# Order of the x1 row loads and the gathers of LoRA's A on one DMA queue, in layer 1 of a two-layer kernel

**Profiler page.** One profiled execution on the slowest core, in us unless ns is written; L12 is line 12 of the kernel. 1 busy time (PEld: TensorE's weight loads), 2 busy tenths in 40 slices (PEclk: granted clock), 3 DMA queues, 4 the chain that ended last, 5 costly groups with the idle time before them and its releaser, 6 DMA issues.

```text
span 1310.2 us, 22551 instructions
## 1 busy us (share of the span) xinstructions
PE 1073.7 (82%) x7798; PEld 745.7 (57%) x7798; DVE 564.9 (43%) x1259; ACT 253.6 (19%) x684; POOL 306.7 (23%) x261
## 2 busy tenths in 40 slices
PE   0006888989878888869999999899995558999998
PEld 0004555655555555534444444699994447777776
DVE  5984778777787777811010222522100102212211
ACT  3292111212212112210000000322213211100000
POOL 6641343333333333323322343100000000000000
PEclk9997999999999899979999999899997778999999
DMA  5123456654555544354433331464113331142231
GB/s 114 52 84 107 117 149 175 186 150 132 144 170 179 155 141 132 117 198 150 140 127 101 109 113 65 97 116 46 17 63 95 85 96 60 42 139 96 85 109 49
DMA packets 172726, 147.43 MB, mean 113 GB/s; under 512 B 108701, under 2 KB 136861, under 8 KB 172552
## 3 DMA queue, kind: packets, MB, share of 16 engines
q1 hardware_dynamic: 159352, 119.47, 32.8%
q0 software_dynamic: 7472, 26.88, 6.0%
q10 hardware_dynamic: 5856, 0.44, 0.3%
HBM read 115.17 MB, written 31.58 MB: 112 GB/s over the span
## 4 chain that ended last, share of the span: by engine, by line
PE 64%; DMA 11%; SPq 8%; DVE 7%; issue 4%; ACT 3%; ACTq 1%; DVEq 0%; POOL 0%; POOLq 0%
PE ps L983 24%; PE ps L953 18%; DMA ruv<-k_pad 7%; PE ps L859 7%; PE ps L875 6%; SPq L352 3%; PE ps L1020 3%; SPq L341 3%; PE ps L1076 2%; DMA act<-x_rows 2%; DVE act L1289 2%; DMA sorted_rows<-act,slot 1%; PE ps L939 1%; ACT w L643 1%; ACT w L650 1%
## 5 line engine op out<-in xcount | busy, mean ns | idle before, releaser
L859 PEld LDWEIGHTS ps<-ruv,act 128*128 128x128 bf16 x3072 | 190.1, 100 | 141.4 <-issue 70.5
L859 PE MATMUL ps<-ruv,act 128*128 128x136 bf16 x3072 | 220.7, 228 | 38.4 <-ACT w L666 38.2
L1255 DVE COPY_PREDICATED ps<-w,ps 128x384 f32<-128x384 uint8 (+7 forms) x768 | 211.9, 325 | 85.5 <-PE ps L859 76.6
L953 PE MATMUL ps<-w,act 128*128 x544 | 238.1, 595 | 0.9 <-ACT act L708 0.8
L983 PE MATMUL ps<-mt,xs 128*128 128x512 f32 x768 | 184.3, 399 | 0.0
L875 PE MATMUL ps<-ruv,w 128*32 128x512 f32 (+3 forms) x1536 | 156.3, 502 | 30.1 <-DMA ruv<-k_pad 27.4
L540 POOL TENSOR_TENSOR ruv<-w,cst 128x408 bf16<-128x408 bf16 x128 | 118.4, 948 | 261.7 <-PE ps L859 197.1
L953 PEld LDWEIGHTS ps<-w,act 128*128 128x128 f32 x544 | 102.5, 191 | 123.7 <-issue 123.7
L983 PEld LDWEIGHTS ps<-mt,xs 128*128 128x128 f32 x768 | 144.7, 189 | 36.5 <-issue 7.4
L983 PE MATMUL ps<-w2t,xs 128*128 128x356 f32 (+1 forms) x864 | 143.0, 328 | 3.3 <-DVE w2t L1352 3.3
L983 PEld LDWEIGHTS ps<-w2t,xs 128*128 128x128 f32 x864 | 142.7, 191 | 3.6 <-issue 3.6
(11 more groups left out here) (200 smaller groups left out, 844.0 us busy)
## 6 DMA issues: line engine op xcount, KB each, us to landing
ruv<-k_pad SPq DMA_DIRECT2D x128, 256.0 KB, 5.3
act<-code_lo SPq DMA_DIRECT2D x128, 128.0 KB
act<-x_rows SPq DMA_DIRECT2D x32, 512.0 KB, 3.9
ruv<-sorted_rows SPq DMA_DIRECT2D x17, 520.0 KB, 3.5
w<-in_x SPq DMA_DIRECT2D x64, 128.0 KB, 5.3
out_rows<-act SPq DMA_DIRECT2D x16, 512.0 KB, 2.9
w<-in_L_ffn_W SPq DMA_DIRECT2D x8, 512.0 KB, 4.6
w<-in_L_cond_W SPq DMA_DIRECT2D x8, 512.0 KB, 4.7
```

The costliest lines, as they stand in the source:

```text
L859: mm = pe.matmul(ps[:, 2 + 2 * j + g, at:at + A17 * 8], oh[pr % 2][:, g, k * P:k * P + P], lb[pr % 2][:, g, part].rearrange("p o a -> p (o ...
L953: mm = pe.matmul(ps[:, bank, :], y_t[j % 2][:, k], w01[:, bass.ds(kind * (KC * L) + (L * k + TC * half), TC)], start=(k == 0), stop=(k == ...
L1255: ve.copy_predicated(rows[:, :, :, 0:w], m.unsqueeze(3).broadcast_to([P, 2, 8 * (end - first), w]), rows[:, :, :, w:2 * w]).then_inc(mux[s ...
```

**Timings so far.**

| | us |
|---|---|
| median of 3 runs | 1308.97 (1302.68 to 1309.72) |
| the profiled execution | 1312.11, span 1310.2 |
| TensorE (PE) busy | 1073.7 (82% of the span) |
| VectorE, GpSimd, ScalarE busy | 564.9, 306.7, 253.6 |
| chain that ended last, by engine | PE 64%, DMA 11%, SP queue 8%, DVE 7% |
| of which DMA `act<-x_rows`, the row loads | 2% |
| idle before L1008, the transposes of x1 | 46.5, of it 45.1 ended by DMA `act<-x_rows` |

**Computes.**

```python
x = x + L0_ffn(L0_cond(x, lengths), ...)          # layer 0: S4 convolution, then a 4/8-bit dequantised linear
x = x + L1_ffn(L1_cond(x, lora_ids), ...)         # layer 1
# x is (32, 64, 1024) float32: 2048 tokens, 64 to a sequence
def L1_cond(X):
    inter = einsum('bwr,bsw->bsr', lora_A[ids], X)             # A: (64, 1024, 16), one row per sequence
    return einsum('bsd,od->bso', X, W) + b + 2.0 * einsum('bsr,bwr->bsw', inter, lora_B[ids])
def L1_ffn(x):
    H = x @ W.T + b ;  z = x @ A                               # A: (1024, 32)
    weights = soft top-2 gate of H[:, 1::2, :8] and z[:, 1::2], scaled by two global maxima
    return H + ((z * (weights @ LiMEs)) @ Bmat) * 0.5
```

**Change tried.** In the loop over units 2 to 7 the load of a unit's second row tile (2v + 1) is issued before the four gathers of the unit instead of after them. The first row tile, all waits, buffers and transfers, and the other engines' programs are as they were.

```diff
-            x1_row_tile(3)
-            for v in range(2, 8):
-                x1_row_tile(2 * v)
-                lora_in(v)
-                x1_row_tile(2 * v + 1)
+            for t in range(3, NT):
+                x1_row_tile(t)
+                if t % 2 and t >= 5:
+                    lora_in(t // 2)
             sp.wait_ge(wb_out, 64)
```

**Predicted.** TensorE's idle waits for row loads bound the stage: six units at 15.4 us, 92.3 together, would take about 46, saving 46 (33 at a low clock). Taking 43 off 1308.97 gave 1266 us, range 1256 to 1279.

**After the run.** The edit saved 2.9% of the run time.

| | before | after |
|---|---|---|
| median, us | 1309.35 (4 runs, 1302.68 to 1310.64) | 1270.59 (4 runs, 1265.15 to 1274.04) |
| ratio | | 0.971, 95% interval 0.966 to 0.976 |
| profiled execution: time, span | 1312.11, 1310.2 | 1265.15, 1263.1 |
| the stage: first transposes of x1 to first gate product | 983.78 to 1095.77 | 977.53 to 1047.15 |

The kernel became 38.8 us faster by the medians. From here on "the stage" is the stretch in the last line.

What follows compares the result with a forecast made beforehand.

Steps and rivals of the forecast that it cites:

- The second row load sits behind gathers that wait for a product; moved ahead of them it lands in time: Layer 1's x1 transposes: seven row-load waits, 45.1 us together; issuing the load before the gathers removes six of them.
- The gathers take 4.16 us of the queue: In a unit, the queue issues four gathers of A for 4.16 us before the second row load goes out.
- A unit takes 7.6 us afterwards, six of them 46: Two transposes of 1.09, product 3.69, about 1.7 for the rest: 7.6 a unit instead of 15.4; six take about 46.
- the queue's loop over two units: Gathers 4.16, row issues 1.05, landing 4.0, transposes 1.1, product 3.7: 14.0 or 7.0 a unit, so it nearly binds.
- 1.7 us a unit: Estimate for the small products and ScalarE's copies between, within the 7.6 us a unit afterwards.
- 43 us instead of 46: Saving taken off 1308.97 us, between 46 for six units and 33 if the clock stays low.
- a clock that might stay low: If TensorE's clock stays low in the stage, a unit is nearer 9.8 us and the saving 33 us.
- The lower clock behind the idle time goes too: Second tile's transposes took 1.97 us after 7.01 us idle, the first's 1.09; afterwards both are counted at 1.09.
- The way to the other side: gathers and loads in flight together slow each other until the product waits for A: Each product waits for A as long as transposes waited for rows; stays at about 1309 us; chance of same 0.03.

**Why the prediction was right: a wait and 4.9 us of issue were in line ahead of every second load.**

The main cause. Before the change, six of the eight units ran through this line: the product of an earlier unit ends; the queue then reads four ids and issues four gathers, 4.9 us; then the second row tile is loaded, 3.6 us to landing; then TensorE goes on. Of these 8.5 us TensorE had work for 1.5 (small products and the first tile's transposes) and stood idle for about 7 a unit. In the stage, from the first transposes of x1 to the first gate product, this line was nearly the whole loss: with the load moved ahead of the gathers but still made to wait for the same product, the stage took 72.9 us, against 112.0 before and 69.6 after the change, so taking the 4.9 us of queue work out of the line gave 39.1 us where the whole change gave 42.4 (about 29 of the 39 are six times 4.9, about 8 are shorter busy time at a higher granted clock). Nor do the gathers cost much by themselves: left ahead of the load but waiting for the product of one unit earlier (and landing in a part of SBUF that nobody reads, so that units 2 to 7 multiplied by the A of units 0 and 1) they left a stage of 64.2 us. It is their order that cost: long issue work that may begin only at an event on the critical path, ahead of a load that the path needs next.

Point by point:

- *The second row load sits behind gathers that wait for a product; moved ahead of them it lands in time.* Right. TensorE's waits for row loads in the stage fell from 45.1 us in seven to 7.7 us in three.
- *The gathers take 4.16 us of the queue.* Mis-sized: this counts from the first issue. The reading of the first id precedes it, and from the product's end to the load's issue it is 4.9 us.
- *A unit takes 7.6 us afterwards, six of them 46.* Too low: the six units took 51.3 us, 8.55 each, 6.77 of them busy and 1.79 idle. The 7.6 itself holds for a unit that no queue holds up: with every wait for a product taken out of the loop (and the gathers landing where nobody reads) six units took 44.9 us, 7.5 each. The step that failed is the queue's loop over two units (gathers, the load of the next unit's first tile, transposes, product), put at 14.0 us and so taken as not binding. The chain of the kernel after runs through that loop twice:

```profile
987.73 0.45 SPq L382
...
992.47 4.56 DMA act<-x_rows
997.08 0.67 PE ps L1007 x4
997.77 0.61 ACT act L767
...
998.51 1.83 PE ps L1007 x8
1000.35 4.36 PE ps L1019 x16
...
1021.97 0.28 SPq L382
...
1026.53 5.62 DMA act<-x_rows
1032.20 3.38 PE ps L1007 x16
1035.57 3.82 PE ps L1019 x16
```

  From the end of one product to the end of the second after it these are 17.0 and 17.4 us. The largest term missing is the transposes: the prediction counted one tile, 1.1 us, but both tiles of the unit stand between the landing and the product, 3.3 and 3.4 us, part of it at a low clock (granted 0.74 and 0.58). The gathers took 4.7 and 4.6 us instead of 4.16, the products 4.4 and 3.8 instead of 3.7; issue and landing of the load, 4.6 and 5.6, lie around the 5.05 that it counted. So the loop did bind, and in front of each of these transposes TensorE waited 3 us for the load: 6.1 of the 10.7 us idle in the six units, put at nothing in the sum. The rest is mostly ScalarE's copies, 4.6 us, for which the sum had allowed as part of 1.7 us a unit. The prediction took 43 us instead of 46 for another reason, a clock that might stay low (its 9.8 us a unit for that case are not worked out); that this covered the loop is luck. The stage gave 42.4, the medians 38.8.
- *The lower clock behind the idle time goes too.* Right for the most part, and it is about a fourth of the stage's gain: the same 288 TensorE instructions were busy for 54.1 instead of 63.8 us, at a granted clock of 0.93 instead of 0.76. The Trainium skill, page "TensorE: Matmul & The Clock Gate", section "What's actually happening", puts it in one sentence: "the default state is throttled, and activity releases the throttle." The trace agrees: in the kernel before, the transposes of a tile took 1.97 us behind 7.0 us of idle time, at a granted clock of 0.50 (1.2 GHz), and 1.09 us right behind a product, at 1.00 (2.4 GHz). Some of it stayed: in one unit of the kernel after, the transposes behind 1.5 us of waiting for ScalarE still took 1.94 us at 0.50.
- *The way to the other side: gathers and loads in flight together slow each other until the product waits for A.* It did not come. The loads' median from issue to landing in this stage went from 4.2 to 4.4 us, with a longest of 5.6, and no product waited for a gather.

The Trainium skill's page "DMA: Bandwidth & Descriptors", section "Rules for kernel authors", advises to issue a DMA early and wait for it late. Here that was not needed once the gathers were out of the way: issued at the product's end but ahead of the gathers, the load landed in 3.3 us and left a stage only 3.3 us longer than issued early (72.9 against 69.6).

What stays open: the last 3 to 5 us of the stage between the kernel after (69.6), the one whose load waits for the product ahead of the gathers (72.9) and the one whose gathers wait a unit earlier (64.2). These are single profiled executions, in which the granted clock of the stage differs as well (0.91 to 0.97), and the times of the three overlap. Open too is why the kernel without any wait for a product, 1261.04 us, is about 14 us by the ratios below the kernel after, when its stage is shorter by 5.6.

**What to carry to other kernels.**

On a queue that issues in order, look not only for a wait ahead of a load but for what the queue does between the wait's end and the load's issue, and follow the chain of waits through its single pieces: register reads and four small gathers were 4.9 us, of which the timeline's group of four issues showed 4.16. Put loads that the critical path needs next ahead of work that has a whole unit of time left, even if both are released by the same event. Then walk the queue's next loop term by term, with everything that TensorE must do between the landing and the product: here one tile's transposes were left out, and the loop bound. When idle time of some microseconds a unit goes, ask of the work behind it at which clock it ran: here a fourth of the stage's gain came from there.

**What was not expected of the hardware.**

In this stage a gather by an id cost the issuing queue far more than its issue: of 1.2 us for one (four in 4.9 us), the issue is 0.37 to 0.39 us, the read of the id 0.27, and register work and gaps the rest. And the issue of a row load is not always short: in the stage of the kernel after, where gathers and loads lie closer together, one took 1.93 us where the median is 0.44; the longest in the stage before was 0.58. What held it up no run shows.
